# Eight images through a vision tower on one Trainium2 core: the next image's convolution inside this one's linear attention

## The chip, the cores and the metric

The kernel runs on one core of a Trainium2 chip and the time is the device time of one execution, in microseconds (us). The core's engines each run their own queue of instructions: TensorE (PE, with its weight loads shown apart as PEld), VectorE (DVE), ScalarE (ACT), GpSimd (POOL) and SyncE (SP, which here only issues transfers). They wait for one another through counting semaphores.

## The reference, cut to what matters

```python
h = _L0_tok_ref(x, W, b)                       # 3x3 convolution, stride 2: 8 images of 64x112x112 -> 3136 tokens x 192
h = h + _L0_attn_ref(_layernorm(h), ...)       # attention over channels: softmax of a 24x24 Gram block per head
h = h + _L0_ffn_ref(_layernorm(h), ...)        # 192 -> 768 -> 192 with gelu; the first 6 tokens go through two of
                                               # five small networks ("class" tokens), chosen by a gate
h = h + _L1_attn_ref(_layernorm(h), ...)       # causal linear attention, 12 heads of 16:
#   v = X @ Wv.T ; kv = k outer v ; F, G, H = running sums of kv with three weights
#   out = q @ (alpha*F + beta*G + gamma*H)
#   out = (out - mean(out)) / sqrt(var(out) + 1e-5)      # per head, over its 16 columns
#   return out @ Wo.T
h = h + _L1_ffn_ref(_layernorm(h), ...)        # mixture of 16 experts; each image's tokens compete for 64 places an expert
```

The output of the linear attention is linear in `v` with one weight per token and head, so taking the mean over a head's 16 columns off the output is the same as taking it off the columns of `Wv`.

## The kernel before, in words

All arithmetic is in 32 bits. An image's 3136 tokens are 28 chunks of 112 tokens, and four chunks make a quad: seven quads an image (`NQ = 7`, `T = 112`, `D = 192`). The image's hidden state `h` stays in the on-chip memory, 112 partitions by 28 chunks. `U` is a scratch area that the stages share, `W` holds all weights, `PS` is the accumulator memory of eight banks. The order on each engine is written out by hand, and the program of each engine is: `conv_stage(0)`, then a loop over images 0 to 6 of `image(b)` and `conv_stage(b + 1, after=b)`, then `image(7)`, the last rows and the mixture of experts. Work "of image b" below means inside that loop.

Stages of one image, in order:

- **Convolution** (`conv_stage`). TensorE: `conv` (L455 to 465) makes ten products for two chunks, so 20 for a quad, each recorded as two passes of 192 columns (L463); then `gram_of` (L472 to 478) adds the quad's normalised tokens to a Gram matrix. VectorE: `with_bias` writes the result into `h` (L1335), `stats` measures it (L1285 to L1294), `normal_quad` writes the normalised copy `xg` (L1347). In the same loop the image before is finished: `picks` and TensorE's `fill` (L448 to 452) write the places its tokens got in the experts, ScalarE's `residual` (L975), GpSimd's L1975 and VectorE's `unrouted` (L1319) make its output rows, and SP stores them.
- **Mixing algebra** (L497 to 528, L1378 to 1409), a chain of small products and vector operations on the Gram matrix, and then **mixing** (`stage_c`, VectorE's `mixed`): one 192 by 192 product for each chunk, added to `h`.
- **Feed-forward** (`fc1_of`, `fc2_of`; gelu on ScalarE, L1018; VectorE's `fed`). The class tokens' network runs in between: `class_hidden`, `class_back`, `class_flags`, `class_out` (30 products against `atom_out`, L586) on TensorE, the matching steps on VectorE between `fed` calls.
- **Running sums** of the attention's scores (`stage_f`, then a chain on VectorE that ends at L1585).
- **Linear attention** (`stage_h`), quad by quad. TensorE's order in a quad: `head` (queries, keys and values; L695, L699), `turn_keys` and `turn_queries` (L706), `turn_outputs` (L738) and `project_outputs` (L435) of the quad before, then for chunks 0 to 3 `scores` (L762), `carried` (L786), `outputs` (L799), `new_state` (L773). VectorE: `rope` (L1596, L1599), `mean` (L1642, L1645), `variance` (L1650), `squares_summed` (L1606), `normalise` of the next quad (L1277), `masked` (L1622: scores out of the accumulator, TensorE's next `scores` waits for it), `weigh` (L1633: outputs out of the accumulator, TensorE's next `carried` waits for it). GpSimd: `summed`, `rotated` (L1885), `centred`, `normal`.
- **Router** (`stage_i`, L863, L872) and **routing algebra** (L1739 to 1781, a chain on VectorE).

## Time and profile before

| | us |
|---|---|
| median of 3 runs | 5645.69 |
| lowest, highest | 5623.86, 5647.07 |
| the profiled execution | 5641.91 |
| its span, first to last instruction | 5640.1 |
| PE busy in the span | 4834.0 |
| DVE, ACT, POOL busy | 2964.3, 1827.8, 1650.2 |

The span is cut into stages by the times at which marking instructions start. "Busy" of TensorE is the time in which some product is recorded as running. PEclk is the granted clock of TensorE, as a share of 2.4 GHz: 1.00 is that level and 0.50 is 1.2 GHz; a value between is a stretch with both. Indices of images count from 0; most rows below are of image 3, whose linear attention begins at 2332 us.

### The profile page before, as it was taken

To read this page: it belongs to the slowest core of one execution; us is meant where nothing else is said; L and a number is where in the kernel's file an instruction comes from. 1 tells how busy PE (TensorE), PEld (TensorE's weight loads), DVE (VectorE), ACT (ScalarE), POOL (GpSimd) and SP (SyncE) were. 2 spreads that over 40 slices of the span, in tenths; PEclk is the share of its full clock that TensorE was granted. 3 is DMA by queue.
4 is the path that set the end of the run, shared out by engine and by line. 5 is a ranking of instruction groups with operands and counts; after the bars stand their busy time and mean duration, and the time that the engine had idled before them with its cause. 6 is when DMAs were issued, how large, how long until landed. Compare 5 with 4: busy or idle time off the path is not lost.

```text
span 5640.1 us, 147299 instructions
## 1 busy us (share of the span) xinstructions
PE 4834.0 (86%) x54264; PEld 3909.3 (69%) x54264; DVE 2964.3 (53%) x8406; ACT 1827.8 (32%) x4014; POOL 1650.2 (29%) x2318
## 2 busy tenths in 40 slices
PE   6989889898889889898898988898898988988698
PEld 6667677677667676677676776676766776767466
DVE  4347652675436662566436654466625664356432
ACT  1224432343224432344223432244323442234211
POOL 0125311351115410352113511253203521135244
PEclk8989889898889889898898979898898988979699
DMA  4000120003000030001100030000300020000133
GB/s 154 1 1 1 30 64 0 1 0 93 1 0 1 1 92 1 1 1 57 37 0 1 1 92 1 0 1 8 85 1 1 0 69 18 15 1 1 55 109 84
DMA packets 122330, 152.29 MB, mean 27 GB/s; under 512 B 6309, under 2 KB 116002, under 8 KB 121762
## 3 DMA queue, kind: packets, MB, share of 16 engines
q1 hardware_dynamic: 115490, 134.54, 8.2%
q0 software_dynamic: 6528, 13.51, 0.9%
q8 instruction: 206, 3.38, 0.3%
q14 instruction: 106, 0.87, 0.0%
HBM read 102.81 MB, written 45.23 MB: 26 GB/s over the span
## 4 chain that ended last, share of the span: by engine, by line
PE 57%; issue 15%; DVE 11%; POOL 7%; ACT 3%; DMA 3%; DVEq 2%; POOLq 0%; SPq 0%; ACTq 0%; PEldq 0%
PE PS L598 10%; PE PS L616 8%; PE PS L435 5%; PE PS L463 4%; PE PS L427 4%; PE PS L762 3%; PE PS L918 3%; PE PS L799 3%; PE PS L786 2%; DMA xs<-xin 2%; POOL U L1924 2%; PE PS L928 2%; PE PS L706 2%; POOL U L1928 2%; POOL qk L1885 2%
## 5 line engine op out<-in xcount | busy, mean ns | idle before, releaser
L1854 POOL TENSOR_TENSOR h<-h,W 112x768 f32 x112 | 202.4, 1807 | 1454.6 <-DVE xh L1277 1454.6
L598 PE MATMUL PS<-xT,W 96*128 96x448 f32 x1344 | 568.0, 583 | 63.5 <-DVE U L1509 39.8
L1298 DVE TENSOR_TENSOR h<-h,PS 112x384 f32 (+1 forms) x336 | 178.8, 543 | 722.7 <-PE PS L616 644.7
L598 PEld LDWEIGHTS PS<-xT,W 96*128 96x128 f32 x1344 | 273.4, 206 | 328.6 <-issue 319.2
L1277 DVE TENSOR_SCALAR xh<-h,mv,rs 112x192 f32 (+1 forms) x1120 | 414.1, 425 | 143.3 <-ACT h L1162 61.6
L960 ACT ACTIVATE xT<-PS 96x448 f32<-96x448 f32 x560 | 288.8, 536 | 591.6 <-PE PS L427 585.5
L463 PE MATMUL PS<-W,xs 128*112 128x192 f32 x2240 | 421.4, 352 | 64.6 <-DMA xs<-xin 51.5
L616 PE MATMUL PS<-W,U 128*112 128x192 f32 x2688 | 450.3, 328 | 9.3 <-ACT U L1018 5.8
L616 PEld LDWEIGHTS PS<-W,U 128*112 128x112 f32 x2688 | 433.8, 177 | 29.3 <-issue 17.6
L463 PEld LDWEIGHTS PS<-W,xs 128*112 128x112 f32 x2240 | 400.0, 193 | 77.2 <-issue 42.0
L1018 ACT ACTIVATE U<-PS,W 128x448 f32<-128x448 f32 x336 | 213.0, 634 | 731.0 <-PE PS L598 731.0
L1622 DVE TENSOR_TENSOR U<-PS,W 112x336 f32<-112x336 f32 x896 | 391.0, 499 | 65.0 <-PE PS L762 64.6
L427 PE MATMUL PS<-W,xh 112*96 112x112 f32 x2240 | 350.1, 296 | 81.4 <-DVE xh L1277 67.3
L435 PE MATMUL PS<-W,xT 96*112 96x216 f32 (+1 forms) x1792 | 388.4, 366 | 16.2 <-ACT xT L1120 15.3
L695 PE MATMUL PS<-W,xT 96*112 96x384 f32 x896 | 355.9, 523 | 36.3 <-ACT xT L960 34.2
L427 PEld LDWEIGHTS PS<-W,xh 112*96 112x96 f32 x2240 | 274.8, 145 | 152.2 <-issue 124.8
L762 PE MATMUL PS<-U 32*112 32x112 f32 x5376 | 302.1, 291 | 72.5 <-DVE U L1622 47.0
L435 PEld LDWEIGHTS PS<-W,xT 96*112 96x112 f32 x1792 | 325.3, 194 | 38.3 <-issue 28.3
L1885 POOL TENSOR_TENSOR qk<-U 112x384 f32<-112x384 f32 x224 | 222.8, 995 | 348.0 <-DVE U L1599 346.1
L762 PEld LDWEIGHTS PS<-U 32*112 32x112 f32 x5376 | 239.3, 183 | 121.0 <-DVE U L1622 55.8
L1975 POOL TENSOR_TENSOR U<-h,W 112x384 f32<-112x384 f32 x112 | 123.7, 1122 | 647.4 <-DVE U L1319 405.5
L786 PE MATMUL PS<-state,U 128*112 128x192 f32 x1344 | 297.4, 363 | 12.5 <-DVE U L1633 6.2
(281 smaller groups left out, 8801.2 us busy)
## 6 DMA issues: line engine op xcount, KB each, us to landing
xs<-xin SPq DMA_DIRECT2D x112, 560.0 KB, 5.3
rows<-h SPq DMA_DIRECT2D x56, 343.0 KB
out<-U SPq DMA_DIRECT2D x56, 336.0 KB, 2.9
W<-wi SPq DMA_DIRECT2D x16, 576.0 KB, 5.1
W<-wo_e SPq DMA_DIRECT2D x16, 576.0 KB, 5.9
W<-packed SPq DMA_DIRECT2D x1, 6720.0 KB, 20.5
W<-packed SPq DMA_DIRECT2D x1, 5472.0 KB, 15.6
W<-rows,gi POOLq DMA_INDIRECT x72, 2.9
```

The lines of the kernel that those rows point to most:

```text
L427: t = tr(PS[0:DH, first + p, (2 * k + j) * T:(2 * k + j + 1) * T], xh[:, 2 * p + j, k * DH:(k + 1) * DH], ident[0:T, 0:T])
L435: m = mm(PS[0:T, bk, j * n:(j + 1) * n], x[:, k, 2 * p + j, :], weight[:, k, at:at + n], start=k == 0, stop=k == 1)
L463: m = mm(o, xs[:, p, plane, (2 * j + row) * OUTW:(2 * j + row + 2) * OUTW], conv_w[:, tap, :], start=tap == 0, stop=tap == TAPS - 1)
L598: m = mm(PS[:, 2 + f % 4, 0:4 * T], halves["fc1"][:, k, f * 128:(f + 1) * 128], xT[:, k, :, :].rearrange("p c t -> p (c t)"), start=k == 0 ...
L616: m = mm(PS[0:T, 6 + p, j * D:(j + 1) * D], hid[:, k, 2 * p + j, :], fc2[:, k, :], start=k == 0, stop=k == FT - 1)
L695: m = mm(bank(2 + c, T, 2 * D), xT[:, k, c, :], halves["wqkv"][:, k, 0:2 * D], start=k == 0, stop=k == 1)
L762: m = mm(PS[0:T, 2 + j, k * T:(k + 1) * T], kT[lanes, k, :], qT[lanes, c % 3, k, :], start=True, stop=True)
L786: mm(PS[0:T, k // 2, (k % 2) * 12 * HD:(k % 2 + 1) * 12 * HD], qT[:, c % 3, k, :], state[:, c % 2, k, :, :].rearrange("p j d -> p (j d)"), ...
L960: A(xT[:, :, 2 * p:2 * p + 2, :], bank(bk, DH, 4 * T).rearrange("p (k c t) -> p k c t", k=2, c=2), ACT.Copy).then_inc(S["xt_ready"], 1)
L1277: m = ts(xh[:, c, :], one(ch(hx, i, c)), one(ch(mv[n], i, c)[:, :, 0:1]), ch(rs[n], i, c), ALU.subtract, ALU.mult)
L1622: tt(att[:, c % 2, :, j, :], bank(2 + j, T, 3 * T).rearrange("p (k t) -> p k t", k=3), spread(tri, 1, 3), ALU.mult).then_inc(S["s_out"], 1)
L1885: tt(qk[:, c, :, 0:HD], rope1[:, c, :, :], rope2[:, c, :, :], ALU.add).then_inc(S["qk_ready"], 1)
```

## The change

- `image` is cut into `front` (mixing algebra to running sums) and `back` (linear attention to routing algebra). `conv_stage` remains for image 0 alone. For the others, `back(b, more=True)` makes one chunk of image b+1's convolution ahead of each `carried`, into the free half of bank 1 (`conv_chunk`); VectorE's `weigh` adds the bias and writes it to a buffer of its own, `hc`; the quad's statistics, normalised copy and Gram products follow one quad later (`conv_measured`, `conv_normal`, `gram_behind`; the last quad's behind the last projection).
- Finishing image b moves into image b+1's `front`: `residual`, L1975 (`scaled`) and `unrouted` into mixing, `picks` and `fill` into the feed-forward, ahead of each quad's `fc2_of`.
- The values' weights are centred once at the start (three VectorE operations), and `mean` and `centred` are gone. `variance` moves ahead of the second `rope` of a quad.
- The normalised quad of the linear attention is made on ScalarE (`normal`, Identity with scale and bias) in place of VectorE's `normalise`.
- `atom_out` no longer stays on the chip: two halves of 15 products are loaded into `U` for each image (`load_piece`), and `class_out` is split in two, quads 2 and 4; VectorE takes each half out ahead of that quad's `fed`.

```diff
+            def conv_chunk(b, i, c, o):
+                p, j = c // 2, c % 2
+                pe.wait_ge(S[f"x_in{p}"], 16 * (b * NQ + i) + 16)
+                for tap, (plane, row) in enumerate(((0, 0), (1, 0), (2, 0), (3, 1), (2, 1))):
+                    m = mm(o, xs[:, p, plane, (2 * j + row) * OUTW:(2 * j + row + 2) * OUTW], conv_w[:, tap, :],
+                           start=tap == 0, stop=tap == TAPS - 1, skip_group_check=True)
...
@@ tensor, feed-forward
+                def fed_quad(i):
+                    if after is not None:
+                        fill(after, i)
+                    fc2_of(i)
                 class_hidden()
-                fc2_of(0)
+                fed_quad(0)
                 class_back()
...
-                class_out()
-                fc2_of(2)
+                class_out(0)
+                fed_quad(2)
+                pe.wait_ge(dE.sem, dE.value(b, "out3"))
+                fc1_of(3)
+                turn_next(3)
+                fed_quad(3)
+                fc1_of(4)
+                turn_next(4)
+                class_out(1)
+                fed_quad(4)
                 pe.wait_ge(dE.sem, dE.value(b, "res"))
...
@@ tensor, linear attention: carried
                     if c == 0:
                         pe.wait_ge(S["h3_ready"], 2 * g + 2)
+                    if more:
+                        conv_chunk(b + 1, i, c, PS[0:T, 1, D:2 * D])
...
+                        else:
+                            if not last:
+                                pe.wait_ge(S["qt_out"], 4 * (b * NQ + i) + 4)
+                                turn_pair(i + 1, 0)
+                            if more and not first:
+                                gram_behind(i)
...
                     project_outputs(NQ - 1, p, last=True)
+                if more:
+                    pe.wait_ge(S["st_out"], 4 * (b * NQ + NQ) + 1)
+                    gram_of(b + 1, NQ - 1)
...
@@ scalar, linear attention
                     for c in range(3):
                         keys_turned(i, c + 1)
                         queries_turned(i, c + 1)
+                        if c == 1 and more and not first:
+                            conv_deviation(b + 1, i - 1)
                         state_out(i, c)
-                    if more:
+                        if c == 0 and not last:
+                            normal(i + 1)
...
@@ vector, mixing and feed-forward
                 def mixed(i, prepare_next):
+                    if after is not None:
+                        dve.wait_ge(S["x_kept"], NQ * after + NQ + 1)
+                        hold(dve)
+                        unrouted(after, i)
+                        dve.wait_ge(S["rows_written"], 16 * (after * NQ + i) + 32)
...
                 def fed(i, amid=lambda: None):
+                    if after is not None:
+                        picks(after, i)
...
+                outs(0)
                 fed(2)
...
+                next_quad(3)
+                fed(3)
+                next_quad(4)
+                outs(1)
                 dE.mark(stt(cres[:, :], cbias[:, :], cext[:, 0:1], cres[:, :], ALU.mult, ALU.add), "res")
+                fed(4)
...
@@ vector, linear attention: weigh and stage_h
+                    if more:
+                        m = tt(ch(hc, i, c), PS[0:T, 1, D:2 * D].unsqueeze(1), w("tok_b").unsqueeze(1), ALU.add)
                     m.then_inc(S["o_out"], 1)
...
                     rope(i, 0)
                     if not first:
-                        mean(i - 1, 1)
+                        variance(i - 1, 1)
                     rope(i, 1)
-                    if not first:
-                        variance(i - 1, 1)
...
-                    if more:
-                        normalise(b * (TPASS * NQ) + 3 * NQ + i + 1, i + 1, 2)
...
                     masked(i, 1)
+                    if more and not first:
+                        conv_measured(i - 1)
+                    weigh(i, 0)
+                    masked(i, 2)
+                    if more and not first:
+                        conv_normal(b + 1, i - 1)
+                    weigh(i, 1)
+                    masked(i, 3)
                     if not first:
                         h3_stats(i - 1)
...
@@ sync
+            with sp.Fori(0, nb - 1) as b:
+                with sp.Fori(0, NQ) as i:
+                    load(b + 1, i)
+                sp.wait_ge(S["h3_ready"], 2 * NQ * b + 2 * NQ + 2)
+                load_piece(0)
+                kept_and_stored(b)
+                sp.wait_ge(pE.sem, pE.value(b + 1, "out0"))
+                load_piece(1)
```

## Rows read from the trace of the kernel before

**Rows 1.** The page's transfers: count, size of one, median us from issue to landing.
```profile
xs<-xin SPq DMA_DIRECT2D x112, 560.0 KB, 5.3
```
**Rows 2.** Instructions of L1379, an image's first of the mixing algebra.
```profile
L1379 DVE COPY U<-PS x8: 353/354/354, 101.7 to 4674.8; 96x192 f32<-96x192 f32 x8
```
**Rows 3.** Windows: convolution, routing algebra, linear attention; PE, PEld, DVE, ACT, POOL, PEclk, DMA, GB/s.
```profile
2636.00:2708.00 72.00, 65.35 (x410) 64.11 (x410) 46.24 (x170) 28.65 (x43) 13.72 (x12) 0.93 0.58 166
2623.00:2636.00 13.00, 10.56 (x50) 9.22 (x50) 11.67 (x19) 3.83 (x7) 0.00 (x0) 0.87 0.31 79
2332.00:2597.00 265.00, 232.92 (x4821) 190.52 (x4822) 173.92 (x455) 103.51 (x283) 128.82 (x203) 0.92 0.00 1
```
**Rows 4.** Timeline, PE in the convolution stage: start, duration, instructions.
```profile
2663.66 6.73 PE L463 MATMUL PS<-W,xs 128*112 128x192 f32 x40
2670.23 0.49 PE L476 MATMUL PS<-U 112*96 112x192 f32 x2
...
2672.21 0.99 PE L451 MATMUL PS<-U 112*128 x8
```
**Rows 5.** Timeline, PE in one quad of linear attention; in brackets the idle time before.
```profile
2409.92 1.54 PE L695 MATMUL PS<-W,xT 96*112 96x384 f32 x4 [0.23 <-issue]
...
2419.05 0.97 PE L738 MATMUL PS<-W,U 112*96 112x112 f32 x8 [0.55 <-POOL qk L1885]
...
2426.13 2.08 PE L762 MATMUL PS<-U 32*112 32x112 f32 x24 [1.03 <-DVE U L1622]
...
2432.98 1.08 PE L762 MATMUL PS<-U 32*112 32x112 f32 x24
...
2445.14 1.54 PE L695 MATMUL PS<-W,xT 96*112 96x384 f32 x4 [0.77 <-ACT xT L960]
```
**Rows 6.** Windows of PE alone: in that quad, and in a feed-forward; busy, PEclk.
```profile
2428.00:2432.00 4.00, 4.00 (x69) 0.57 0.00 0
2841.00:2849.00 8.00, 7.63 (x12) 0.57 0.00 0
```
**Rows 7.** Timeline, the other engines in that quad.
```profile
2414.08 0.49 ACT L1078 ACTIVATE U<-PS 112x384 f32<-112x384 f32 x1 [5.10 <-PE PS L699]
...
2423.04 1.63 DVE L1277 TENSOR_SCALAR xh<-h,mv,rs 112x192 f32 x4
...
2432.84 0.82 DVE L1633 TENSOR_TENSOR U<-PS,cq 112x384 f32<-112x384 f32 x2 [1.03 <-PE PS L799]
...
2438.20 1.75 DVE L1622 TENSOR_TENSOR U<-PS,W 112x336 f32<-112x336 f32 x4 [0.39 <-PE PS L762]
```
**Rows 8.** Groups by line: reloads of ScalarE's function table ahead of `residual`.
```profile
L975 ACT ACT_TABLE_LOAD x42 | 53.9, 1283 | 163.9 <-DVE U L1319 163.9
```
**Rows 9.** Timeline, the router's second turn.
```profile
2602.29 1.70 PE L427 MATMUL PS<-W,xh 112*96 112x112 f32 x8 [3.35 <-DVE xh L1277]
```
**Rows 10.** Timeline, image 4: products of the mixing algebra, VectorE in mixing, one `unrouted`.
```profile
2709.99 3.81 PE L503 MATMUL PS<-W,U 96*96 96x192 f32 x16 [0.34 <-DVE U L1382]
...
2743.09 1.02 DVE L1298 TENSOR_TENSOR h<-h,PS 112x384 f32 x2 [0.42 <-POOL h L1854]
...
2747.79 1.02 DVE L1298 TENSOR_TENSOR h<-h,PS 112x384 f32 x2 [0.42 <-POOL h L1854]
...
2637.16 1.40 DVE L1319 SCALAR_TENSOR_TENSOR U<-U,prs,xh 112x192 f32<-112x192 f32 x4
```
**Rows 11.** Timeline, image 4's feed-forward: first `fc2_of`, VectorE's class chain, `class_out`, fourth `fc1_of`.
```profile
2784.69 8.05 PE L616 MATMUL PS<-W,U 128*112 128x192 f32 x48
...
2789.61 0.33 DVE L1478 TENSOR_SCALAR cdiag<-W,cflag 6x6 f32<-6x6 f32 x2
...
2825.67 2.77 PE L586 MATMUL PS<-W,csel 128*6 128x192 f32 x60
...
2841.37 8.91 PE L598 MATMUL PS<-xT,W 96*128 96x448 f32 x14 [4.94 <-DVE U L1509]
```
**Rows 12.** Timeline, start of the program.
```profile
1.46 2.62 DVE L1242 MEMSET qk<- 112x3072 f32 x1 [1.46 <-PEq L2119]
```

More of the change, by code:

```diff
@@ L48 @@
 NEG = -1.0e30
-STAGE_COLUMNS = 11520
-MIX_COLUMNS = 2692
+STAGE_COLUMNS = 10608
+STARTS = {"class": 2692, "sums": 2692, "route": 2692, "kept": 5228}
+PIECE = 15
+PIECE_AT = 7728
+GRAM_AT = 144
 GROUPS = {
@@ L1072, in image, with back, deviations, normal @@
                         "state0")
+            def back(b, more):
+                def deviations(n, steps, chunks, name):
+                    steps.mark(A(rs[n][:, chunks], mv[n][:, chunks, 1], ACT.Sqrt, bias=eps_ln[0:T]), name)
+                def normal(i):
+                    q = b * (TPASS * NQ) + 3 * NQ + i
+                    for p in range(2):
+                        act.wait_ge(S["turned"], 2 * q + p + 1)
+                        hold(act)
+                        for c in (2 * p, 2 * p + 1):
+                            m = A(xh[:, c, :], one(ch(hx, i, c)), ACT.Identity, scale=ch(rs[2], i, c),
+                                  bias=ch(nbias, i, c))
+                        m.then_inc(S["xh_ready"], 1)
                 def v_out(i, p):
@@ L1946, in stage_h @@
                     rotated(i, 0)
-                    if not first:
-                        centred(i - 1, 1)
                     rotated(i, 1)
```

463 lines of the change are left out of this document (224 added, 239 removed).

## The prediction, made before the changed kernel was run

> **What bounds the kernel now.** I read the page first: the input's 112 transfers land in 5.3 us each [rows 1], and TensorE is the busiest engine. Then the starts of L1379, the first instruction of an image's mixing algebra: seven periods of (4674.8 - 101.7) / 7 = 653.3 us [rows 2]. So the time is eight images and a short end, and what the change does to one period counts seven times (image 0 has its convolution ahead of everything, as now). Then the windows by stage [rows 3]: the convolution stage is 72.0 us with TensorE busy for 65.35; the routing algebra before it 13.0; the linear attention 265 us with TensorE busy for 232.92 and VectorE for 173.92. The question is therefore what a convolution costs when it leaves a stage that TensorE fills and enters another that TensorE also fills. Last the timelines: one quad of the attention lasts 2445.14 - 2409.92 = 35.2 us, and in it TensorE stands still only briefly, 0.55 us for GpSimd's L1885, 1.03 for VectorE's masked scores, 0.77 for ScalarE's L960 [rows 5], and it runs 4 us at a mean granted clock of 0.57, between the levels of 2.4 and 1.2 GHz, after the gap of 1.03 [rows 6].
>
> **Convolution stage: -72 us.** It is gone for images 1 to 7, with the waits in it. The 20 products of it that TensorE ran under the routing algebra saved nothing there, since VectorE's chain sets those 13 us.
>
> **Linear attention: +61 us.** Work: a quad's convolution is 40 passes, 2670.23 - 2663.66 = 6.6 us at the full clock, its Gram products 2672.21 - 2670.23 = 2.0 us [rows 4]. Seven convolutions and six Gram groups (the seventh comes in the tail) are 46.2 + 12.0 = 58 us on the engine that sets the pace.
>
> Does a gap take some of it? Follow one quad from the start of `head`, before and after. VectorE loses `mean` and `normalise` (1.63) [rows 7], which should bring the masks forward. But `variance` now stands before the second `rope`, and it needs ScalarE's square of the outputs, which stands behind `v_out` on ScalarE's queue. `v_out` starts 2414.08 - 2409.92 = 4.2 us into the quad, when TensorE has made the second chunk's values [rows 7]. With two more operations of 0.5 us each the square is done at 5.9; until then VectorE holds back the second `rope` and all behind it. GpSimd's `rotated` of chunk 2, for which TensorE's L738 waits, then comes about 1.5 us later, so L738's gap grows from 0.55 to about 2, while the gap of 1.03 before the masked scores closes. Net: the masks come 0.7 us later than now. The 0.77 us before `head` goes, since the last chunk's convolution covers it. These two cancel. In the second half VectorE has per chunk 1.75 us of masks, 0.82 of `weigh` [rows 7] and 0.35 of bias, plus 2 us of statistics or normalised copy; TensorE's chunk grows from 4.2 to 6.2 us, so VectorE keeps up except behind the third statistics, where `carried` waits about 0.45 us: 3 us an image. ScalarE takes `normal` and two table reloads of 1.28 us for each quad, because Identity after Sqrt reloads now [rows 8]; both fall where TensorE has 2 us of convolution more before it needs ScalarE's next copy. Sum: 58 + 3 = 61 us, a quad 44 us. Bounds: if every gap and slow stretch of a quad closes, the quad grows by 8.6 - 0.8 - 0.55 - 1.03 - 1 (products paced by the masks: L762 takes 2.08 us here, 1.08 in the next chunk [rows 5]) - 1.7 (4 us at 0.57) = 3.5 instead of 9: 23 us. If the 2 us gap brings a slow stretch in each quad and the additions are late by one operation, 80.
>
> **Tail of the attention and router: +3.5 us.** TensorE's last Gram group waits for VectorE's `conv_normal`, which now stands behind the statistics of L1285 and ahead of the chain that releases the router's second turn at 2602.29, now late by 3.35 [rows 9]. That is some 1.7 us of VectorE (as much as `normalise`) and 2 us of TensorE (4 at the low clock) ahead of the router, less what the shorter chain without `mean` and `centred` saves, which I put at half of it. Bounds 1 and 5.
>
> **Mixing algebra: +1.5 us.** It follows the routing algebra directly, so TensorE comes to it from an idle stretch: the 16 passes of L503 take 3.81 us now [rows 10], partly at the full clock, and some 5.1 at the low one.
>
> **Mixing: +11 us.** VectorE paces it: a quad is 2747.79 - 2743.09 = 4.70 us with only 0.42 idle. `unrouted` adds 1.40 us and its waits some 0.2 to each quad [rows 10]: 7 x 1.6 = 11. The transfers keep up at that pace, and ScalarE's and GpSimd's shares fit beside it. Bounds 8 (the first quads hide it) and 16 (TensorE falls to the low clock because it waits more).
>
> **Feed-forward: +13 us.** `fill` is 0.99 us of TensorE [rows 4] ahead of each `fc2_of`: 7. New waits: `fill` needs `picks`, and in quad 0 VectorE's `picks` stand behind the class chain, which ends with L1478 at 2789.9, while TensorE is ready for `fc2_of` at 2784.7 [rows 11]. That is 5.7 us of idle TensorE; after a stop of 4.94 us the clock was at 0.57 for 8 us [rows 6], so 3.5 more. In quads 1, 2 and 4 the `picks` stand behind the flags or behind the sums of `class_out`: 0.7 + 2.1 + 2.5. Removed: the stop of 4.94 us before the fourth `fc1_of` [rows 11], since VectorE now takes the sums during the `fc2_of` before, and the slow stretch after it, 8 x 0.43 = 3.5. 7 + 9.2 + 5.3 - 8.4 = 13. `class_out`'s products (2.77) only split. The pieces of `atom_out` arrive long before use: the first is sent when the attention ends, some 100 us ahead, the second two quads ahead. Bounds 5 and 18. Image 0 has no `fill`: -8.5 there.
>
> **Start: +2 us.** The memsets (2.62 for the longest [rows 12]) and the centring now follow the weights' arrival, and the first images' transfers wait for them; less is loaded ahead of the second quad. 0 to 5.
>
> **The sum.** A period: -72 + 61 + 3.5 + 1.5 + 11 + 13 = +18. Seven of them +126, image 0's feed-forward -8.5, start +2, the last image's attention without convolution 0 (its quad loses and gains the same 0.7): +120. The profiled execution is 5641.9 us, span and 1.8 around it, 3.8 under the median of 5645.7; the forecast is 5641.9 + 120 = 5762.
>
> **Rivals.**
> *The attention absorbs the convolution* (faster). Mechanism: VectorE, freed of `mean` and `normalise`, delivers masks and rotated keys in time, so that the gaps of a quad close and TensorE's clock stays up. For it: L738 and L762 wait for just these engines [rows 5]. Against it: `variance` ahead of `rope`. With all gaps closed the quad grows by 3.5 us, 23 an image in place of 61: 5762 - 7 x 38 = 5496. It decides from 6.5 us of growth a quad downward (120 / 49 = 2.5 less than my 9); half-way it gives 5610.
> *The clock alone.* The added passes are dense and on all 128 lanes, and the convolution stage holds 0.93 against the attention's 0.92 [rows 3], so the rows speak weakly for it. If only the slow stretches go, 1.7 us for each of seven quads, in all eight images: 5762 - 8 x 12 = 5666, no difference that can be told. The Trainium skill, page "TensorE: Matmul & The Clock Gate", section "Loop structure matters more than you think", says that the loop nest decides whether matmuls stay warm, and that dense work without waits in between does it. By that rule this rival is the likely one. The trace agrees only in that the slow stretch follows a wait.
> *Worse.* ScalarE's reloads or VectorE's additions hold up TensorE in each quad: growth of 80, mixing 16: 5762 + 7 x 24 = 5930.
> *That it doesn't do what it says*, a convolution chunk that waits for its transfer, I exclude: each half of the input is free 20 us before its next use, against 5.3 us to land [rows 1].
>
> **How the numbers follow.** About 0.5%, 28 us, is what a measurement of this kernel can tell from no change. Forecast (5690 to 5840) 0.56, absorption 0.20, clock alone 0.12, worse 0.12. Slower: 0.56 + 0.12 = 0.68; same: 0.12; faster: 0.20. The range reaches half-way into absorption and into the lower part of worse: 5580 to 5860, leaving out some 0.1 on each side.
>
> **What would show it.** Right: no stretch without attention or mixing between L1780 and L1379; a quad near 44 us; idle of 2 us before L738's line; 5 to 6 us of idle before the first `fill`; the 4.94 us before the fourth `fc1_of` gone; a mixing quad near 6.3 us. The forecast is wrong if a quad stays under 41.7 us, or if TensorE does not wait for `picks` in quad 0.

## The result, and the profile after

The changed kernel takes 5803.97 us (median of 4 runs, 5801.91 to 5810.94), the kernel before 5646.38 in the same comparison: a ratio of 1.0291, with a 95% interval of 1.0263 to 1.0318. It is 158 us slower; the forecast was 120 slower. The profiled execution took 5802.18 us, with a span of 5800.4, which is 160 more than the kernel before's.

The first instruction of an image's mixing algebra (L1379 before, [rows 2]) is L1422 now, and the last of the routing algebra (L1780 before) is L1845. One line of the trace for each: count, shortest, median and longest in ns, first and last start in us.

```profile
L1422 DVE COPY U<-PS x8: 353/354/355, 100.2 to 4812.5; 96x192 f32<-96x192 f32 x8
L1845 DVE TENSOR_SCALAR posx<-posx,W x8: 239/240/240, 726.6 to 5425.7; 112x28 f32<-112x28 f32 x8
```

A period is (4812.5 - 100.2) / 7 = 673.2 us, 19.9 more than before. Where it went shows in windows of one whole period, image 3, cut at the same places in both kernels: mixing algebra and mixing; feed-forward and running sums; the first six quads of the attention; its last quad with tail, router and routing algebra; and, before, the convolution stage. The cuts are the first L1379 (L1422), `fc1_of`, first and seventh `head`, and L1780 (L1845). Columns as in [rows 3]. First the kernel before:

```profile
2056.80:2115.00 58.20, 40.60 (x227) 35.63 (x226) 37.05 (x127) 12.47 (x22) 13.85 (x8) 0.82 0.00 1
2115.00:2336.30 221.30, 194.21 (x957) 146.59 (x957) 77.71 (x218) 60.56 (x104) 30.51 (x44) 0.91 0.00 0
2336.30:2550.30 214.00, 193.78 (x4104) 158.23 (x4104) 144.52 (x375) 86.08 (x237) 106.48 (x168) 0.94 0.00 1
2550.30:2635.60 85.30, 65.87 (x927) 53.34 (x927) 49.87 (x133) 35.44 (x86) 24.28 (x37) 0.78 0.05 12
2635.60:2707.90 72.30, 65.50 (x410) 64.25 (x410) 46.35 (x171) 28.65 (x43) 13.72 (x12) 0.93 0.58 166
```

And the changed kernel, which has no fifth stage:

```profile
2092.20:2173.20 81.00, 53.25 (x226) 46.97 (x226) 55.77 (x154) 24.68 (x50) 25.94 (x20) 0.67 0.20 56
2173.20:2408.40 235.20, 202.20 (x1018) 157.20 (x1018) 90.03 (x254) 62.36 (x108) 30.84 (x44) 0.91 0.03 12
2408.40:2665.70 257.30, 238.19 (x4424) 204.37 (x4424) 146.37 (x421) 98.08 (x266) 96.61 (x157) 0.95 0.09 26
2665.70:2771.20 105.50, 74.09 (x955) 60.10 (x955) 54.91 (x161) 35.49 (x85) 21.65 (x34) 0.72 0.07 23
```

All eight images cut in this way give this balance (us over the whole execution; the forecast is the prediction's own terms times their number):

| | before | after | difference | forecast |
|---|---|---|---|---|
| convolution stage of images 1 to 7 | 497.7 | 2.5 | -495 | -504 |
| mixing algebra and mixing | 480.8 | 627.0 | +146 | +87.5 |
| feed-forward and sums | 1774.8 | 1858.1 | +83 | +82.5 |
| attention, tail, router: images 0 to 6 | 2099.3 | 2540.8 | +441.5 | +451.5 |
| the same, last image | 311.5 | 297.0 | -14.5 | 0 |
| start | 101.7 | 100.2 | -1.5 | +2 |

The 40 us that the forecast lacked are therefore mixing, 59 too little, less 14.5 that the last image's attention gave back and some 4 of smaller terms. The sum for the attention was right; the experiments show that this was luck.

### The profile page after: what moved, and what is told of

Same layout as the page of the kernel before. It is cut to its first block, busy times and chain, and to the rows that moved or that the text cites. A ratio compares the mean times of both kernels' runs of the same rounds, so it can differ in the third digit from the quotient of the medians.

```text
span 5800.4 us, 146249 instructions
## 1 busy us (share of the span) xinstructions
PE 4844.7 (84%) x54254; PEld 3952.7 (68%) x54254; DVE 2884.0 (50%) x8147; ACT 1821.7 (31%) x4162; POOL 1541.8 (27%) x2206
## 4 chain that ended last, share of the span: by engine, by line
PE 60%; issue 18%; DVE 10%; POOL 6%; ACT 3%; DVEq 1%; DMA 1%; POOLq 0%; ACTq 0%; SPq 0%
PE PS L616 9%; PE PS L634 8%; PE PS L451 8%; PE PS L475 4%; PE PS L443 4%; PE PS L793 3%; PE PS L954 3%; PE PS L837 2%; POOL U L2002 2%; PE PS L737 2%; PE PS L964 2%; PE PS L819 2%; POOL qk L1963 2%; POOL U L2006 2%; PE PS L688 1%
## 5 line engine op out<-in xcount | busy, mean ns | idle before, releaser
L616 PE MATMUL PS<-xT,W 96*128 96x448 f32 x1344 | 540.3, 560 | 24.1 <-DVE U L1536 19.0
L634 PE MATMUL PS<-W,U 128*112 128x192 f32 x2688 | 491.9, 347 | 0.7 <-ACT U L1052 0.7
L634 PEld LDWEIGHTS PS<-W,U 128*112 128x112 f32 x2688 | 473.9, 191 | 6.0 <-ACT U L1052 1.8
L475 PE MATMUL PS<-W,xs 128*112 128x192 f32 x2240 | 424.7, 340 | 39.9 <-DVE hc L1704 20.4
L616 PEld LDWEIGHTS PS<-xT,W 96*128 96x128 f32 x1344 | 262.9, 198 | 271.0 <-issue 261.4
L1365 DVE TENSOR_TENSOR h<-h,PS 112x384 f32<-112x384 f32 (+1 forms) x224 | 120.8, 539 | 618.7 <-PE PS L634 571.1
L443 PE MATMUL PS<-W,xh 112*96 112x112 f32 x2240 | 359.9, 302 | 81.1 <-DVE xh L1344 73.3
L1700 DVE TENSOR_TENSOR U<-PS,cq 112x384 f32<-112x384 f32 x448 | 184.0, 452 | 486.4 <-PE PS L837 486.4
L1689 DVE TENSOR_TENSOR U<-PS,W 112x336 f32<-112x336 f32 x896 | 390.8, 498 | 60.5 <-PE PS L793 54.6
L451 PE MATMUL PS<-W,xT 96*112 96x216 f32 (+1 forms) x1792 | 398.4, 373 | 23.2 <-ACT xT L1169 22.1
L475 PEld LDWEIGHTS PS<-W,xs 128*112 128x112 f32 x2240 | 369.8, 183 | 57.5 <-DVE hc L1704 30.1
L443 PEld LDWEIGHTS PS<-W,xh 112*96 112x96 f32 x2240 | 283.8, 148 | 151.8 <-issue 121.7
L1920 POOL TENSOR_TENSOR h<-h,W 112x768 f32 x56 | 101.9, 1820 | 985.2 <-DVE xh L1344 985.2
L726 PE MATMUL PS<-W,xT 96*112 96x384 f32 x896 | 349.7, 515 | 15.7 <-issue 8.8
L451 PE MATMUL PS<-U,xT 96*112 96x192 f32 x896 | 252.7, 449 | 114.1 <-ACT xT L995 108.9
L2002 POOL TENSOR_TENSOR U<-U 112x192 f32<-112x192 f32 x224 | 127.5, 590 | 788.9 <-DVE hc L1704 727.7
L451 PEld LDWEIGHTS PS<-U,xT 96*112 96x112 f32 x896 | 215.2, 256 | 130.1 <-DVE h L1365 122.1
```

What stands on the lines that cost most here:

```text
L443: t = tr(PS[0:DH, first + p, (2 * k + j) * T:(2 * k + j + 1) * T], xh[:, 2 * p + j, k * DH:(k + 1) * DH], ident[0:T, 0:T])
L451: m = mm(PS[0:T, bk, j * n:(j + 1) * n], x[:, k, 2 * p + j, :], weight[:, k, at:at + n], start=k == 0, stop=k == 1)
L475: m = mm(o, xs[:, p, plane, (2 * j + row) * OUTW:(2 * j + row + 2) * OUTW], conv_w[:, tap, :], start=tap == 0, stop=tap == TAPS - 1, skip_ ...
L616: m = mm(PS[:, 2 + f % 4, 0:4 * T], halves["fc1"][:, k, f * 128:(f + 1) * 128], xT[:, k, :, :].rearrange("p c t -> p (c t)"), start=k == 0 ...
L634: m = mm(PS[0:T, 6 + p, j * D:(j + 1) * D], hid[:, k, 2 * p + j, :], fc2[:, k, :], start=k == 0, stop=k == FT - 1)
L726: m = mm(bank(2 + c, T, 2 * D), xT[:, k, c, :], halves["wqkv"][:, k, 0:2 * D], start=k == 0, stop=k == 1)
```

## Experiments

Each run is given with its ratio to the kernel before, measured beside it on the same chip; the changed kernel is at 1.0291. The kernel before took 5636 to 5647 us on these chips, so a difference in us between rows of different chips is sure to some 10 us only; the ratios have less of this.

| run | what | us | ratio | interval |
|---|---|---|---|---|
| one_tap | changed, 4/5 of the moved convolution left out | 5561.73 | 0.9840 | 0.9813 to 0.9867 |
| variance_back | changed, `variance` behind the second `rope` | 5720.13 | 1.0133 | 1.0101 to 1.0165 |
| picks_early | changed, `picks` early | 5687.58 | 1.0075 | 1.0055 to 1.0095 |
| gram_late | changed, last Gram products later | 5777.14 | 1.0219 | 1.0187 to 1.0252 |
| bias_first | changed, GpSimd's order in mixing | 5801.53 | 1.0273 | 1.0247 to 1.0299 |
| repaired | picks_early, gram_late and bias_first together | 5606.91 | 0.9941 | 0.9920 to 0.9962 |
| repaired_var | these three and variance_back | 5514.54 | 0.9778 | 0.9762 to 0.9794 |
| centred_alone | before, values' weights centred | 5611.16 | 0.9964 | 0.9950 to 0.9978 |
| outs_early | before, class sums early | 5551.59 | 0.9841 | 0.9812 to 0.9871 |
| both_small | centred_alone and outs_early together | 5527.94 | 0.9803 | 0.9774 to 0.9832 |
| both_act | both_small, and the attention's copy on ScalarE | 5437.81 | 0.9628 | 0.9594 to 0.9663 |
| both_act_var | both_act, and `variance` ahead | 5532.36 | 0.9803 | 0.9771 to 0.9835 |

### Does TensorE pay for the moved convolution? (one_tap)

```diff
+                taps = ((0, 0), (1, 0), (2, 0), (3, 1), (2, 1))
+                for tap, (plane, row) in enumerate(taps if type(b) is int else taps[:1]):
...
```

> The changed kernel with one of the five products of each convolution chunk in the attention (images 1 to 7; four of five are left out, so the tokens of these images are not the reference's): 32 of 40 passes of a quad go, 0.8 x 6.6 = 5.3 us of TensorE, and everything else (transfers, sums, statistics, Gram products, waits) stays. Theory A, TensorE paces the attention and work on it costs its own length: a quad falls from 41.7 to about 36.4 us, 49 quads give 260 us, 5545 us, range 5520 to 5575. Rival B, absorption: the convolution sits in gaps that the other engines leave, so taking it out opens these gaps again; with the forecast's bound of 3.5 us of 9 a quad, 49 x 5.3 x 0.4 = 104 us, 5700 us.

Measured: 5561.73 us, 242 less than the changed kernel. First the quad of the changed kernel on TensorE, from one `head` (L726 now) to the next (start, duration, in brackets the idle time before):

```profile
2579.68 1.54 PE L726 MATMUL PS<-W,xT 96*112 96x384 f32 x4 [0.28 <-issue]
...
2589.69 0.97 PE L769 MATMUL PS<-W,U 112*96 112x112 f32 x8 [1.43 <-POOL qk L1963]
...
2598.11 1.79 PE L475 MATMUL PS<-W,xs 128*112 128x192 f32 x10
...
2621.37 1.54 PE L726 MATMUL PS<-W,xT 96*112 96x384 f32 x4 [0.28 <-issue]
```

It lasts 2621.37 - 2579.68 = 41.7 us, with the convolution's chunk at 1.79 us (L475). The same two lines of one_tap:

```profile
2500.82 1.54 PE L727 MATMUL PS<-W,xT 96*112 96x384 f32 x4 [0.28 <-issue]
...
2537.22 1.54 PE L727 MATMUL PS<-W,xT 96*112 96x384 f32 x4
```

36.4 us: 5.3 us of work taken out, 5.3 us gained. No gap opened. The mean over images 1 to 6 says the same: the first six quads fall from 260.1 to 228.4 us, 5.3 a quad. Theory A holds for them and absorption is out: what TensorE gets to do there it pays in full. The last quad with its tail falls by 2.8 us only (103.9 to 101.1), and that is what the 242 lack of theory A's 260.

### What are the values' centring, the copy on ScalarE and the early `variance` worth? (centred_alone, both_act, both_act_var, variance_back)

The last image, which runs the new attention with no convolution in it, had quads of 34.0 us from the second on, where the kernel before has 33.6 to 36.5 in its loop. So something in the rest of the change pays. The first three runs build the new attention up in the kernel before, one part after the other (the last two also carry the early sums, next section).

```diff
-                        mean(i - 1, 1)
...
-                    mean(i, 0)
...
-                        centred(i - 1, 1)
...
+            dS.mark(tt(v_heads, v_heads, spread(v_mean, 3, HD), ALU.add), "vmid")
```

> The kernel before with one part of the change alone: the values' weights centred at the start, `mean` and `centred` gone; the convolution stage, VectorE's `normalise` and the order of `variance` stay as they were. It is to tell what the changed kernel's last image shows, whose attention runs without a convolution: six quads in 208 us, against 212 to 215 in the loop of the kernel before and 225 in its last image. Theory A, the centring does it: VectorE's mean (0.73) and GpSimd's centring are off the path to L738 and to the masks, the gaps of a quad shrink, and the low-clock stretch that follows a gap goes in most quads; 7 to 10 us an image, 56 to 80 us: 5567 to 5590 us. Rival B, it is the normalised copy on ScalarE or the earlier `variance`, which are not in this kernel: a mean of 0.5 us a half quad off VectorE moves no wait of TensorE, and the time stays within 15 us of 5646.

Measured: 5611.16 us, 25 us less than before: between the two theories. The quad shows why it is so little (the profiled execution, 5580.37 us, was the shortest of eleven). L738 and the second masked scores, in one quad of centred_alone (the two `head`s stand at 2431.07 and 2467.07):

```profile
2440.12 0.97 PE L738 MATMUL PS<-W,U 112*96 112x112 f32 x8 [0.46 <-POOL qk L1879]
...
2447.21 2.70 PE L762 MATMUL PS<-U 32*112 32x112 f32 x24 [1.05 <-DVE U L1629]
```

The gap of 1.03 us that waits for VectorE's masks [rows 5] is still there, at 1.05, and with it the low clock behind it (L762 takes 2.70 us, 1.05 in the next chunk). Then the copy on ScalarE:

```diff
-                        normalise(b * (TPASS * NQ) + 3 * NQ + i + 1, i + 1, 2)
...
+                        if c == 0 and more:
+                            normal(i + 1)
```

> The kernel before with the centred weights, the early sums (5528 us together) and the attention's normalised copy on ScalarE as in the change, with `variance` still behind the second `rope`. The changed kernel's last image, without a convolution, had quads of 34.0 us; the centring alone gave 34.6 with one of 36.0 us in six. Theory A, the missing part is VectorE's 1.63 us of `normalise` ahead of the masks: quads of 34.0 us, 0.6 to 1 us x 56 = 35 to 55 us: 5475 to 5495 us. Rival B, it is the place of `variance`: no change, 5520 to 5535 us. Rival C, two table reloads of 1.28 us a quad on ScalarE delay its copies, which TensorE waits for when no convolution lies between: 5545 us or more.

Measured: 5437.81 us, 90 less than both_small, well beyond theory A's 35 to 55, and 3.7% faster than the kernel before. One quad:

```profile
2427.42 1.54 PE L696 MATMUL PS<-W,xT 96*112 96x384 f32 x4 [0.37 <-ACT xT L961]
...
2436.47 0.97 PE L739 MATMUL PS<-W,U 112*96 112x112 f32 x8 [0.46 <-POOL qk L1893]
...
2442.86 1.74 PE L763 MATMUL PS<-U 32*112 32x112 f32 x24 [0.34 <-ACT U L1108]
...
2459.70 1.54 PE L696 MATMUL PS<-W,xT 96*112 96x384 f32 x4 [0.15 <-ACT xT L961]
```

The wait for the masks is gone (TensorE waits 0.34 us for ScalarE there), and the quad is 32.3 us. Windows over the first six quads of image 3 tell how much of that is the clock (PEclk is the third figure from the end); centred_alone, which has the same attention as both_small, then both_act:

```profile
2324.90:2536.20 211.30, 194.89 (x4105) 159.61 (x4105) 134.33 (x352) 85.33 (x237) 97.35 (x157) 0.93 0.00 1
```

```profile
2259.90:2459.70 199.80, 186.44 (x4105) 151.50 (x4105) 126.38 (x328) 96.50 (x261) 97.21 (x157) 0.97 0.00 1
```

The same 4105 products are busy for 8.4 us less, because the granted clock rises from 0.93 to 0.97 (busy time times clock is 181 us in both); only some 3 of the 11.5 us are idle time. Now `variance` ahead of the second `rope`:

```diff
+                    if not first:
+                        variance(i - 1, 1)
                     rope(i, 1)
-                    if not first:
-                        variance(i - 1, 1)
```

> As the run before it, with `variance` ahead of the second `rope` as well, which is the changed kernel's attention without the convolution. If the place of `variance` is what gives quads of 34.0 us, this kernel is at 5475 to 5495 us and the one before it at 5528; if the copy on ScalarE is, both are at 5475 to 5495 us. By the forecast's step (the earlier `variance` makes L738's line wait 1.5 us longer and closes the gap ahead of the masks, a net of nothing) the two are within 15 us of each other.

Measured: 5532.36 us: this order costs 94.5 us, and eats all that ScalarE's copy gave. One quad:

```profile
2435.80 0.97 PE L739 MATMUL PS<-W,U 112*96 112x112 f32 x8 [1.43 <-POOL qk L1893]
...
2442.19 1.75 PE L763 MATMUL PS<-U 32*112 32x112 f32 x24 [0.34 <-ACT U L1108]
```

The wait for GpSimd's rotated keys is 1.43 in place of 0.46 us, and nothing closes for it: 0.34 stays 0.34. The counter-test in the changed kernel takes the same lines back:

> The changed kernel with `variance` back behind the second `rope`. The forecast's step: with it ahead, GpSimd's `rotated` and L738's line come later (the idle there is 1.43 us in the changed kernel, 0.55 in the kernel before) and the gap of 1.03 us ahead of the masked scores is closed; both cancel. By that step the idle of 1.43 falls to about 0.5, about as much appears ahead of the masked scores, and the time stays within 20 us of 5804. Rival: the wait for `variance` is the quad's only open gap and its removal is a gain of 1.4 us in 42 quads, 60 us: 5745 us. Rival on the other side: the masks come so late that TensorE falls to the low clock in each quad as in the kernel before: 1.7 us more in 49 quads, 5885 us.

Measured: 5720.13 us, 84 less: the first rival, and more than it had. From the second on, the first six quads of images 0 to 6 last 40.6 to 41.0 us now, and their granted clock is 0.97 where the changed kernel's window above has 0.95:

```profile
2544.46 1.54 PE L726 MATMUL PS<-W,xT 96*112 96x384 f32 x4 [0.28 <-issue]
...
2553.51 0.97 PE L769 MATMUL PS<-W,U 112*96 112x112 f32 x8 [0.46 <-POOL qk L1963]
...
2585.17 1.54 PE L726 MATMUL PS<-W,xT 96*112 96x384 f32 x4 [0.28 <-issue]
```

```profile
2377.20:2625.70 248.50, 234.53 (x4424) 201.10 (x4424) 147.30 (x421) 97.85 (x266) 97.06 (x157) 0.97 0.09 26
```

In the changed kernel these quads are near 41.7, 42.7, 44.3 or 47.0 us: 1.0 is the wait, the rest is low clock behind it (0.92 over a quad of 44.3 us, 0.85 over one of 47.0, 1.00 over one of 41.7). In the profiled executions the whole attention gains 97 us, and mixing is 13 us longer in this run; why, is not shown.

### The feed-forward (picks_early, outs_early)

```diff
                     normalise(b * (TPASS * NQ) + NQ + i + 1, i + 1, 1)
+                    if after is not None and i >= 0:
+                        picks(after, i)
...
-                    if after is not None:
+                    if after is not None and i == NQ - 1:
                         picks(after, i)
```

> The changed kernel with VectorE's `picks` of a quad moved ahead of the class chain, the flags, the gelu's selection and the sums, right behind the normalised copy of the next quad, so that TensorE's `fill` finds them ready. Theory A, the four waits are the price of the order: 5.58 + 0.67 + 2.21 + 2.31 = 10.8 us of idle TensorE go in each of seven images, and with them 0 to 3.5 us at the low clock behind the first: 7 x (10.8 to 14.3) = 75 to 100 us, 5704 to 5729 us. Rival B, TensorE then waits for something else at the same places (ScalarE's gelu, the class chain's own product): less than half comes back, 5765 to 5800 us.

Measured: 5687.58 us, 116 less, more than the range. The changed kernel's `fill` (L465) in quads 0, 1, 2 and 4 of image 4, and the fourth `fc1_of` (L616), ahead of which the stop of 4.94 us of [rows 11] stood:

```profile
2874.96 1.86 PE L465 MATMUL PS<-U 112*128 112x16 f32 x8 [5.58 <-DVE U L1373]
2876.65 10.85 PE L634 MATMUL PS<-W,U 128*112 128x192 f32 x48
...
2901.75 1.17 PE L465 MATMUL PS<-U 112*128 112x16 f32 x8 [0.67 <-DVE U L1373]
...
2925.94 1.36 PE L465 MATMUL PS<-U 112*128 112x16 f32 x8 [2.21 <-DVE U L1373]
...
2936.49 9.19 PE L616 MATMUL PS<-xT,W 96*128 96x448 f32 x24
...
2968.65 1.17 PE L465 MATMUL PS<-U 112*128 112x16 f32 x8 [2.31 <-DVE U L1373]
```

All four waits are there, the old stop is not. With the `picks` early:

```profile
2826.05 1.06 PE L465 MATMUL PS<-U 112*128 112x16 f32 x8
2826.97 8.03 PE L634 MATMUL PS<-W,U 128*112 128x192 f32 x48
...
2870.28 1.06 PE L465 MATMUL PS<-U 112*128 112x16 f32 x8
```

The stage falls from 235.2 to 218.6 us: 10.8 of idle time, and 6 that the low clock had cost behind it (`fc2_of` of quad 0 takes 8.03 us here, 10.85 in the changed kernel). Of the other side of the account, the early sums alone:

```diff
-                fed(2)
+                settle(dE, b, "bias")
                 dve.wait_ge(pE.sem, pE.value(b, "out"))
...
+                fed(2)
```

> The kernel before with one move: VectorE takes the class network's sums out of the accumulator ahead of the third quad's `fed` in place of behind it, as the change does (there with the weights in two halves, here whole). TensorE's stop of 4.94 us ahead of the fourth `fc1_of` and the low clock behind it should go. Theory A, as the forecast had it: 4.94 + 3.5 = 8.4 us in each of eight images, 67 us: 5579 us, range 5570 to 5605. Rival B, the sums then hold up the third quad's `fed` and its normalised copy, on which TensorE waits next: less than 20 us come back.

Measured: 5551.59 us, 85 less than the kernel before. The third `fc2_of` and the fourth `fc1_of`, back to back:

```profile
2793.33 8.05 PE L616 MATMUL PS<-W,U 128*112 128x192 f32 x48
2801.22 9.19 PE L598 MATMUL PS<-xT,W 96*128 96x448 f32 x24
```

The gain is 10.4 us an image (the stage is 211.5 in place of 221.9), and neither streamed weights nor two halves are needed for it.

### The tail (gram_late)

```diff
-                if more:
-                    pe.wait_ge(S["st_out"], 4 * (b * NQ + NQ) + 1)
-                    gram_of(b + 1, NQ - 1)
...
+                if more:
+                    conv_normal(b + 1, NQ - 1)
                 dve.wait_ge(S["lg_out"], NQ * b + NQ + 1)
```

(The two steps stand ahead of the routing algebra instead.)

> The changed kernel with the last quad's normalised copy (VectorE) and its Gram products (TensorE) moved behind the router's loop, to where both engines stand still for about 5 us ahead of the routing algebra. In the changed kernel 13.1 us pass from the last attention sum to the router's second turn, 5.8 before; TensorE's first turn of the router stands behind the Gram products, and ScalarE's copy of that turn stands ahead of the square root that the chain to the second turn needs. Theory A, this queue is the tail's whole price: 7 us in each of seven images come back, 49 us: 5755 us, range 5740 to 5775. Rival B, the idle ahead of the routing algebra is VectorE's own path, and the copy of 1.5 us and the Gram products delay it: 20 us or less come back, 5784 to 5800 us.

Measured: 5777.14 us, 27 less. In the changed kernel, TensorE's last Gram products (L484) and the router's second turn (L443), with ScalarE's copy and square root between them:

```profile
2727.01 0.95 PE L484 MATMUL PS<-xg 112*96 112x192 f32 x2 [4.28 <-DVE xg L1405]
...
2736.37 1.70 PE L443 MATMUL PS<-W,xh 112*96 112x112 f32 x8 [2.66 <-DVE xh L1344]
```

```profile
2731.94 1.13 ACT L995 ACTIVATE xT<-PS 96x448 f32<-96x448 f32 x2 [12.60 <-PE PS L443]
2732.97 0.30 ACT L1111 ACTIVATE rs<-mv,W 112x24 f32<-112x24 f32 x1
```

```profile
2733.31 0.19 DVE L1788 TENSOR_SCALAR h<-rs 112x24 f32<-112x24 f32 x1 [6.36 <-ACT rs L1111]
```

ScalarE's queue holds the copy of the router's first turn ahead of the square root (L1111), and that turn stands on TensorE behind the Gram products: VectorE's chain (its next step is L1788), which needs the root, waits 6.36 us for a product that has nothing to do with it. With the products later:

```profile
2720.56 1.70 PE L443 MATMUL PS<-W,xh 112*96 112x112 f32 x8 [3.27 <-DVE xh L1344]
...
2740.95 0.95 PE L484 MATMUL PS<-xg 112*96 112x192 f32 x2
```

The second turn now starts 5.9 us behind the last attention sum, as in the kernel before (5.8), in place of 13.1, and the products lie in what was idle time. The last quad with the tail falls from 103.9 to 96.0 us, as theory A says, some 53 us over seven images. Only 27 arrive; in this profile two feed-forwards are 5 us longer, the first image's six quads 7 and mixing 8 in all. That these stretches are longer because of the edit is not shown.

### Mixing (bias_first)

```diff
+                    add_bias(b, i, 2 * (b * (TPASS * NQ) + i) + 2, "bproj", hc)
                     if after is not None:
                         scaled(after, i)
-                    add_bias(b, i, 2 * (b * (TPASS * NQ) + i) + 2, "bproj", hc)
```

> The changed kernel with one pair of GpSimd's operations in mixing swapped: the bias of a quad (L1920) goes ahead of the scaling of the rows (L1926) that `unrouted` needs. In the changed kernel a mixing quad lasts 8.60 us and one of VectorE's four normalise instructions lasts 1.86 us in place of 0.37, until just the end of L1920. Theory A, the two engines keep each other out of the on-chip memory for the length of an instruction: with L1920 one step earlier it runs beside the statistics, as in the kernel before, the normalise falls from 2.81 to about 1.25 us, a quad to about 7.0 us, and six looped quads in seven images give 6 x 7 x 1.5 = 63 us: 5740 us, range 5725 to 5765. Rival B, the quad is set by the stores and rows that `unrouted` and the sums wait for, or by TensorE at the low clock: the normalise may shorten, but a wait takes its place and the time stays within 10 us of 5804.

Measured: 5801.53 us, no difference in the whole. The trace shows the cause confirmed for the normalise, and not its size in the whole. VectorE in one mixing quad of the changed kernel (`unrouted` is L1386, the normalised copy L1344), then GpSimd's bias (L1920) in it:

```profile
2806.16 2.15 DVE L1386 SCALAR_TENSOR_TENSOR U<-U,prs,xg 112x192 f32<-112x192 f32 x4 [0.81 <-issue]
...
2809.16 2.81 DVE L1344 TENSOR_SCALAR xh<-hc,mv,rs 112x192 f32 x4
...
2814.76 2.15 DVE L1386 SCALAR_TENSOR_TENSOR U<-U,prs,xg 112x192 f32<-112x192 f32 x4 [0.80 <-issue]
```

```profile
2809.45 1.82 POOL L1920 TENSOR_TENSOR hc<-hc,W 112x768 f32 x1
```

And the four instructions of each group by themselves (shortest, median, longest in ns):

```profile
L1344 DVE TENSOR_SCALAR xh<-hc,mv,rs x4: 367/408/1862, 2809.2 to 2811.6; 112x192 f32 x4
L1386 DVE SCALAR_TENSOR_TENSOR U<-U,prs,xg x4: 412/416/1153, 2806.2 to 2807.2; 112x192 f32<-112x192 f32 x4
```

A quad is 2814.76 - 2806.16 = 8.60 us. One normalise takes 1862 ns where its neighbours take 370 to 450, and ends 0.1 us after GpSimd's L1920 (2809.45 + 1.82); one `unrouted` takes 1153 ns beside GpSimd's scaling. With the bias one step earlier:

```profile
2820.55 1.32 DVE L1344 TENSOR_SCALAR xh<-hc,mv,rs 112x192 f32 x4
```

The normalise is free, a quad lasts 7.1 to 7.9 us, and only five quads of an image run in the loop: the stage falls by 4 us, from 81.4 to 77.2, 29 us in seven images where I had written 63. Of these the profiled run (5783 us) shows 19 and the median 2; where the rest goes, this run doesn't show. `unrouted` stays at 2.15.

### All together (both_small, repaired, repaired_var)

> The kernel before with the centred weights and the early sums together, and the convolution left in its own stage. If the two are worth what each is worth alone and do not share a stall, the gains add: by theory A of both 56 to 80 plus 40 to 67 us, 5500 to 5550 us, faster than both kernels. If they share (the low-clock stretches are then counted twice), 5560 to 5590 us.

Measured: 5527.94 us; the single gains, 25 + 85 = 110 off the 5636 of this chip, give 5526, so they add.

> The changed kernel with the three moves that were measured one by one: GpSimd's bias ahead of the scaling in mixing (its trace gave 4 us an image), the `picks` early (116 us in all), the last Gram products behind the router (27 us). Theory A, the places are apart and the gains add: 5804 - 116 - 27 - 2 to 25 = 5636 to 5659 us, that is no faster than the kernel before: moving the convolution then saves nothing, since it costs in the attention (49 quads of 7.7 us) what its stage cost. Rival B, they share stretches at the low clock: 5670 to 5700 us.

Measured: 5606.91 us, better than theory A by 29 to 52 and a little faster than the kernel before (0.9941). The stages of its profiled execution show why: feed-forward 117 us less than in the changed kernel, mixing 30, last quad and tail 52, six quads 8 more. So what gram_late and bias_first gain in their own stages arrives nearly whole here, where alone it did not. Then the fourth move on top:

> The changed kernel with all four moves: the three of `repaired` (5607 us) and `variance` behind the second `rope` (84 us alone). It stands against the kernel with the same centred weights, ScalarE copy and early sums whose convolution stays in its own stage (5438 us), and so prices the move by itself. Theory A, by the traces' parts: -72 for the stage, 6 x 8.3 = 50 for six quads, 10 for the last quad and tail, 15.5 for mixing, 7 for `fill` in the feed-forward = +10.5 a period, 74 us: 5512 us, range 5495 to 5530. Rival B, without slow stretches and waits the move is neutral: 5440 us, within 20 us. Rival C, the low-clock stretches come back where the four meet: 5550 us or more.

Measured: 5514.54 us, theory A's 5512. So four reorderings, with no work changed, take 289 us off the changed kernel (5803.97 to 5514.54) and make it 2.2% faster than the kernel before. And it is 77 us slower than both_act (5437.81; by the ratios, measured on two chips, 85), which has the same attention and leaves the convolution in its own stage. By stage, a mean of images 1 to 6 (us):

| | before | after | repaired_var | both_act |
|---|---|---|---|---|
| mixing algebra, mixing | 60.5 | 81.4 | 78.0 | 60.4 |
| feed-forward, sums | 221.9 | 235.2 | 218.8 | 212.5 |
| six quads | 213.8 | 260.1 | 248.7 | 201.5 |
| last quad, tail, router, routing | 86.0 | 103.9 | 94.6 | 83.4 |
| convolution stage | 71.2 | 0.4 | 0.4 | 72.0 |

The last two columns price the move: -71.6 for the stage, +47.2 for six quads (7.9 each, the work alone), +11.2 for the last quad and its tail, +17.5 in mixing, +6.3 for `fill`: +10.6 a period, 74 us in seven. By stages, the convolution with its statistics and Gram products gains 13 us a period, and the finishing of the image before, which had to leave with it, costs 24 in mixing and the feed-forward. No run moves the one without the other.

## Why the prediction was right, and where it was not

**Convolution stage, -72.** Right: 70.8 a period.

**Linear attention, +61 (with the tail 64.5).** The sum was right (63.1), by two errors that cancel: the terms make some 52 for the first six quads (6 x 6.6 + 5 x 2.0 and most of the 3) and 12.5 for the last one with its tail, and the trace has 46.3 and 17.9. The working held only in its first half. The work term stood nearly: 8.6 us a quad was forecast, one_tap gives 5.3 for 5.3, and both_act against repaired_var 7.9 in the mean and 8.4 between quads without a slow stretch (32.3 and 40.7). The wait of L738's line went to 1.43 (2 forecast), and the 0.45 us ahead of the last `carried` are 0.40. But "these two cancel" was wrong. I let the later rotated keys cost 1.5 us and let the gap ahead of the masks pay for it. That gap closes because `normalise` has left VectorE, with either order of `variance` (0.34 in both_act and in both_act_var), so the order is a loss by itself: 1.0 us a quad and the slow stretches behind it, 84 to 95 us in three pairs of runs. What hid this is a gain that I had bounded and not taken: centring and ScalarE's copy shorten the six quads by 12.3 us (213.8 to 201.5), mostly through the clock. For the six quads, -12.3 for these (before to both_act), +47.2 for the work (to repaired_var) and +11.4 for the order (to the changed kernel) make the 46.3 that the trace has; the steps lead from one kernel to the next, so that they add up is no test of them.

**ScalarE's reloads.** Wrong, and harmless: I took [rows 8] to mean that Identity after Sqrt reloads the table. In the attention of the changed kernel L1119 (the copy, 224 instructions) has no table load in front of it, and in mixing L1010 (`residual`) has none either; the 42 at L975 and 48 at L983 are gone (7 each at L1018 and L1023 are new; in all 180 loads became 104). The Trainium skill, page "ScalarE: Activation LUTs", section "Table sets: the hidden batching unit", says that cheap functions such as identity are in every set; the changed kernel's trace agrees, the loop of the kernel before, where the two alternate, does not. Why there is a load at each turn of that loop, no run shows.

**Tail, +3.5.** Mis-sized: it measured some 10 (17.9 less a quad's 8). I counted VectorE's and TensorE's time ahead of the router and not the queue: ScalarE's copy waits for TensorE and holds back a root that was ready.

**Mixing algebra, +1.5, and mixing, +11.** The algebra costs nothing (22.1 us from L1422 to the first product of mixing, 22.8 in image 4 before). Mixing is the step that failed most: the two came to +20.9 a period where 12.5 was forecast, since a quad lasts 8.60 us, not 6.3. I added 1.40 and 0.2 to a quad of 4.70. In the trace `unrouted` is 2.15 in place of 1.40 and the normalise 2.81 in place of 1.24, together 2.3 us that VectorE stands still beside a GpSimd instruction, and 0.80 us stand ahead of `unrouted` where 0.42 stood. For the normalise bias_first shows the cause; for `unrouted` only the coincidence with GpSimd's scaling does. Durations taken from rows with no such stop were carried into a stage that has them. The trace of the kernel before had the warning: the normalise of a looped quad of mixing, then the normalise of 1.63 us that the prediction takes from [rows 7], instruction by instruction, then two normalises at the start of mixing, and GpSimd's bias beside the first of them:

```profile
2744.02 1.24 DVE L1277 TENSOR_SCALAR xh<-h,mv,rs 112x192 f32 x4
...
L1277 DVE TENSOR_SCALAR xh<-h,mv,rs x4: 367/368/761, 2423.0 to 2424.3; 112x192 f32 x4
...
L1277 DVE TENSOR_SCALAR xh<-h,mv,rs x2: 368/997/1626, 2731.7 to 2733.2; 112x192 f32<-112x192 f32 x2
...
2731.37 1.80 POOL L1854 TENSOR_TENSOR h<-h,W 112x768 f32 x1 [41.21 <-DVE xh L1277]
```

One of the four takes 761 ns where the others take 368, beside GpSimd's L1904, and one in each image's mixing takes 1626 to 1649 and ends 0.1 us behind GpSimd's L1854.

**Feed-forward, +13.** Right, +13.3, term by term: waits of 5.58, 0.67, 2.21 and 2.31 against 5.7, 0.7, 2.1 and 2.5; `fill` 7.1 (218.6 in picks_early less 211.5 in outs_early); the old stop gone. The clock terms on both sides were too small: 6 for 3.5 behind the new waits, and 5.5 for 3.5 behind the old stop (10.4 for 8.4 with the stop itself).

**The small terms.** Image 0's feed-forward -10.4 (-8.5), start -1.5 (+2), the last image's attention -14.5 (0). Of the last, some 6 are for the reason above; the rest is that the kernel before is slower in its last image than in its loop (225 us for six quads against 214).

**The rivals.** Half-way into absorption is (5762 + 5496) / 2 = 5629 us, not the 5610 that the prediction gives. Absorption is refuted for the convolution. Its mechanism, masks in time and the clock up, is real, but it needs no convolution and the early `variance` spent it. The clock alone did not come: over the six quads it is 0.923 to 0.965, in the mean 0.944, against 0.929 before. The Trainium skill's rule that I had set against the forecast, page "TensorE: Matmul & The Clock Gate", section "Loop structure matters more than you think", asks for dense work without waits in between, and here the waits decide. Taking out one wait of a microsecond in a quad raised the mean clock from 0.944 to 0.973 (variance_back) and from 0.950 to 0.965 (both_act_var to both_act); adding the convolution's dense products moved it by 0.01 or less (0.950 to 0.944 with the wait, 0.965 to 0.972 without).

**Of the signs that I had named,** the empty place of the old stage, the 2 us before L738's line (1.43), the 5 to 6 us before the first `fill`, and the vanished 4.94 came true; a quad is 41.5 to 47.1, 43.3 in the mean (44 forecast); the mixing quad of 6.3 did not come true.

## What to carry to other kernels

Moving work from one stage that an engine fills into another that it also fills saves only the waits and the low clock of the first, and drags its helpers (statistics, finishing rows) into stages that had no room for them; here the price is 74 to 85 us even when all orders are mended. Put each step of a change into the kernel before by itself: three of the parts made 3.7%, and the rest took more than that away, 289 us by four orders and the remainder by the move itself. In a queue written out by hand, ask for each instruction that may wait what stands behind it and is ready: a `variance` of 0.5 us, `picks` of 1.1 us and a copy ahead of a square root cost 84, 116 and 27 to 53 us. And take a duration instruction by instruction, with the engines that ran beside it: the mean of four hides the one that stood still.

## What the runs showed of the hardware

A VectorE instruction with its operands in on-chip memory can stand still for as long as a GpSimd instruction beside it runs: 1862 ns for 370, to within 0.1 us of the end of the other, and 1153 ns for 415; with the order changed the first is gone (1.32 us for the four). In the whole changed kernel the 684 normalise instructions (L1344) with no GpSimd instruction beside them take 357 to 381 ns, and of the 42 beside L1920, 36 take 1.55 to 1.87 us. The kernel before shows it too, as told above. The Trainium skill, page "SBUF — State Buffer", section "Who interferes with whom", says that the two engines share a pair of ports, which the first to come can hold for its whole instruction while the other blocks; the traces agree. Not every VectorE instruction is held up: one of the statistics (L1285 in the kernel before) takes 344 ns in the median with GpSimd's L1854 beside it, and 344 with nothing beside it.

A wait of TensorE of 1.43 us in a quad, against 0.46, decides over more than itself. With 0.46 and no wait for masks the granted clock of the six quads is 0.96 to 0.97, with 1.43 it is 0.92 to 0.97, and the quads differ among themselves by up to 5 us. Of the 10.8 us that the early `variance` costs in the first six quads of an image (259.3 against 248.5, mean of images 0 to 6 in the changed kernel and in variance_back), 4.9 are idle time and 5.9 a longer busy time of the same products. Why only some of the quads with this wait have a slow stretch, the runs don't tell.
